# Loading the latent part's weights and first rows during the last chunk's local attention, in SBUF that the projections have left

### Which function is being tuned?

```python
local  = local_attention(heads(q), heads(k), heads(v))        # window 128, 16 heads of 64
pooled = x.reshape(B, 64, 256, D).mean(axis=2)                # 64 latent tokens
rq = x @ rq_w;  rk, rv = split(pooled @ rkv_w)                # 4 latent heads of 64
lat_out = softmax(mask(rq @ rk.T / 8)) @ rv
remote  = lat_out @ rout_w + rout_b
gate    = sigmoid(local @ gl_w + remote @ gr_w)
y = layernorm(x + (gate * local + (1 - gate) * remote) @ out_w + out_b)
y1 = y
out = layernorm(y1 + shared_out(y1) + routed_experts(y1))     # shared: silu(y1 @ sg) * (y1 @ su) @ sd
```

### What does the change do?

The tiles of `p0` get fixed addresses in place of those that the allocator gave, so that the tiles of `p1` that are loaded first lie on tiles of `p0` that are dead by then. `outw` lies on `xfm`, `routw` on `rqw`, `gu` on `qkvw` (all free once the last projection is done), `localre` on `q_sb`, `outbrep` on `ring`; `xres` lies where nothing of `p0` is. The loads are issued from the queues of `p0`. The GpSimd queue issues `routw`, `outw` and the three groups of `gu` after its last ring load, once the last projection is done. The SyncE queue issues the two residual tiles `xres` after the last transpose, the local rows of chunk 0 after chunk 2's store, `outbrep` after the last pooled rows, and the local rows of chunk 1 after the last scores, ahead of the last store. The block still ends with the wait for all four stores.

```diff
@@ -93,6 +93,16 @@
     k.s_wb, k.s_sdb = k.sem("wb_cast"), k.sem("sdb_cast")
     k.lg_mm = k.sem("lg_mm")
     k.s_y1st = [k.sem(f"y1st{i}") for i in range(2)]
+    k.s_outb = k.sem("outb_ld")
+    k.s_lre = [k.sem(f"lre{i}") for i in range(2)]
+    k.s_xres = [k.sem(f"xres{i}") for i in range(2)]
+    AT = lambda n, s, dt, off: nc.alloc_sbuf_tensor_at(n, s, dt, offset=off)
+    k.gu = AT("gu", [128, 16, 2, 8, 128], BF16, GU_OFF)
+    k.outw = AT("outw", [128, 8, 1024], BF16, W0)
+    k.localre = AT("localre", [128, 2, 8, 512], BF16, W0 + 16 * KB)
+    k.routw = AT("routw", [128, 2, 1024], BF16, W0 + 60 * KB)
+    k.outbrep = AT("outbrep", [128, 1024], F32, W0 + 64 * KB)
+    k.xres = AT("xres", [128, 2, 1024], F32, HST_OFF)
     return k
 
 
...
@@ -143,25 +153,27 @@
     c0 = ExitStack()
     S = lambda n, s, dt: c0.enter_context(nc.sbuf_tensor(n, s, dt))
     PS = lambda n, s, dt: c0.enter_context(nc.psum_tensor(n, s, dt))
-    qkvw = S("qkvw", [128, 3, 8, 1024], BF16)
-    rqw = S("rqw", [128, 8, 256], BF16)
-    xown = S("xown", [128, 4, 1024], BF16)
+    AT = lambda n, s, dt, kb: nc.alloc_sbuf_tensor_at(n, s, dt, offset=W0 + kb * KB)
+    qkvw = AT("qkvw", [128, 3, 8, 1024], BF16, 80)
+    rqw = AT("rqw", [128, 8, 256], BF16, 60)
+    xown = AT("xown", [128, 4, 1024], BF16, 168)
     rkvw = xown[:].rearrange("p a (b m) -> p (a b) m", m=512)
-    xfm = [S(f"xfm{i}", [128, 8, 512], BF16) for i in range(2)]
-    q_sb = [S(f"q_sb{i}", [128, 8, 512], BF16) for i in range(2)]
-    k_bd = [S(f"k_bd{i}", [128, 8, 2, 640], BF16) for i in range(2)]
-    v_sb = [S(f"v_sb{i}", [128, 5, 1024], BF16) for i in range(2)]
+    xfm = [AT(f"xfm{i}", [128, 8, 512], BF16, 8 * i) for i in range(2)]
+    q_sb = [AT(f"q_sb{i}", [128, 8, 512], BF16, 16 + 8 * i) for i in range(2)]
+    k_bd = [AT(f"k_bd{i}", [128, 8, 2, 640], BF16, (128, 40)[i]) for i in range(2)]
+    v_sb = [AT(f"v_sb{i}", [128, 5, 1024], BF16, (158, 148)[i]) for i in range(2)]
     xhalo = v_sb[1][:, 1, :]
     xfmh = v_sb[1][:, 2, :].rearrange("p (n m) -> p n m", n=8)
-    local_sb = S("local_sb", [128, 8, 512], BF16)
-    ring = S("ring", [128, RN, 2, 1024], BF16)
-    p_b = S("p_b", [128, 2, 512], BF16)
-    pn_b = S("pn_b", [128, 3, 512], BF16)
-    pT_b = S("pT_b", [128, 2, 512], BF16)
+    local_sb = AT("local_sb", [128, 8, 512], BF16, 32)
+    ring = AT("ring", [128, RN, 2, 1024], BF16, 64)
+    p_b = AT("p_b", [128, 2, 512], BF16, 184)
+    pn_b = AT("pn_b", [128, 3, 512], BF16, 186)
+    pT_b = AT("pT_b", [128, 2, 512], BF16, 189)
     mn_sb = S("mn_sb", [128, 4, 2], F32)
     ssum = S("ssum", [128, 4, 2], F32)
     rvv = S("rvv", [128, 4, 2], F32)
-    pooledlm = S("pooledlm", [128, 512], BF16)
+    pooledlm = AT("pooledlm", [128, 512], BF16, 191)
+    assert nc.sbuf_base <= W0
     ps_pool = PS("ps_pool", [128, 512], F32)
     ps_pr = [PS(f"ps_pr{i}", [128, 512], F32) for i in range(2)]
     ps_sc = [PS(f"ps_sc{i}", [128, 512], F32) for i in range(2)]
@@ -230,6 +242,12 @@
                     e.wait_ge(pool_mm, j - RN + 1)
                 e.dma_start(out=ring[:, j % RN], in_=R3(d["x_all"])[:, j:j + 65:64, :]
                             ).then_inc(s_ring[j % RN], 16)
+        e.wait_ge(pr_mm, pr_base(4))
+        e.dma_start(out=k.routw[:], in_=R3(d["rout_w"])).then_inc(k.s_routw, 16)
+        e.dma_start(out=k.outw[:], in_=R3(d["out_w"])).then_inc(k.s_outw, 16)
+        for i, (j0, j1) in enumerate(GU_GROUPS[:3]):
+            e.dma_start(out=k.gu[:, j0:j1].rearrange("p j a b x -> p j (a b x)"),
+                        in_=d["gu_in"][:, j0:j1]).then_inc(k.s_gu[i], 16)
 
     def sync_p0(e):
         for nm_, _ in CONSTS_SP + CONSTS_SP0:
@@ -256,8 +274,18 @@
         turn(2)
         store(0)
         turn(3)
-        for c in range(1, 4):
+        for T in range(2):
+            e.dma_start(out=k.xres[:, T, :], in_=d["x_own"][T * 128:(T + 1) * 128, :]
+                        ).then_inc(k.s_xres[T], 16)
+        for c in range(1, 3):
             store(c)
+        e.wait_ge(sc_mm, 96)
+        e.dma_start(out=k.localre[:, 0], in_=d["local_sp"][:, :, 0:512]).then_inc(k.s_lre[0], 16)
+        e.wait_ge(pool_mm, 64)
+        e.dma_start(out=k.outbrep[:], in_=d["outbrep_in"]).then_inc(k.s_outb, 16)
+        e.wait_ge(sc_mm, 128)
+        e.dma_start(out=k.localre[:, 1], in_=d["local_sp"][:, :, 512:1024]).then_inc(k.s_lre[1], 16)
+        store(3)
         e.wait_ge(k.s_locsp, 64)
 
     def tensor_p0(e):
...
@@ -645,23 +673,18 @@
 def phase1(k):
     nc, d, t = k.nc, k.d, k.t
     AT = lambda n, s, dt, off: nc.alloc_sbuf_tensor_at(n, s, dt, offset=off)
-    k.gu = AT("gu", [128, 16, 2, 8, 128], BF16, GU_OFF)
     k.y1fm = AT("y1fm", [128, 8, 2048], BF16, Y1FM_OFF)
     k.ps_lg = k.ctx.enter_context(nc.psum_tensor("ps_lg", [128, 512], F32))
     c1 = ExitStack()
     S = lambda n, s, dt: c1.enter_context(nc.sbuf_tensor(n, s, dt))
     PS = lambda n, s, dt: c1.enter_context(nc.psum_tensor(n, s, dt))
-    outw = AT("outw", [128, 8, 1024], BF16, W0)
-    localre = AT("localre", [128, 2, 8, 512], BF16, W0 + 16 * KB)
+    outw, localre, routw, outbrep, xres = k.outw, k.localre, k.routw, k.outbrep, k.xres
     remote = AT("remote", [128, 8, 512], BF16, W0 + 32 * KB)
     mixed = [AT("mixed0", [128, 8, 512], BF16, W0 + 40 * KB), AT("mixed1", [128, 8, 512], BF16, GU_OFF + 56 * KB)]
-    xres = AT("xres", [128, 2, 1024], F32, HST_OFF)
     y0b = AT("y0b", [128, 2, 1024], F32, HST_OFF + 8 * KB)
     C = W0 + 48 * KB
     y1f = AT("y1f", [128, 2, 1024], F32, C)
-    outbrep = AT("outbrep", [128, 1024], F32, C + 8 * KB)
-    routw = AT("routw", [128, 2, 1024], BF16, C + 12 * KB)
-    lsc = AT("lsc", [128, 2, 8, 64], F32, C + 16 * KB)
+    lsc = AT("lsc", [128, 2, 8, 64], F32, C + 8 * KB)
     pm_sb = AT("pm_sb", [128, 2, 512], F32, C + 20 * KB)
     lpn = AT("lpn", [128, 2, 8, 64], BF16, C + 24 * KB)
     lpT = AT("lpT", [128, 2, 512], BF16, C + 26 * KB)
...
@@ -714,11 +735,6 @@
     tr_y1 = lambda T: TR_ORDER.index(("y", T))
 
     def gpsimd_p1(e):
-        e.dma_start(out=routw[:], in_=R3(d["rout_w"])).then_inc(k.s_routw, 16)
-        e.dma_start(out=outw[:], in_=R3(d["out_w"])).then_inc(k.s_outw, 16)
-        for i, (j0, j1) in enumerate(GU_GROUPS[:3]):
-            e.dma_start(out=k.gu[:, j0:j1].rearrange("p j a b x -> p j (a b x)"),
-                        in_=d["gu_in"][:, j0:j1]).then_inc(k.s_gu[i], 16)
         e.wait_ge(s_outb, 16)
         for T in range(16):
             e.wait_ge(s_xres[T % 2], 16 * (T // 2 + 1))
@@ -736,20 +752,13 @@
 
     def sync_p1(e):
         def load_local(c):
-            if c >= 2:
-                e.wait_ge(mix, 8 * (c - 1))
+            e.wait_ge(mix, 8 * (c - 1))
             e.dma_start(out=localre[:, c % 2], in_=d["local_sp"][:, :, c * 512:(c + 1) * 512]
                         ).then_inc(s_lre[c % 2], 16)
 
         def load_x(T):
             e.dma_start(out=xres[:, T % 2, :], in_=d["x_own"][T * 128:(T + 1) * 128, :]
                         ).then_inc(s_xres[T % 2], 16)
-
-        load_local(0)
-        e.dma_start(out=outbrep[:], in_=d["outbrep_in"]).then_inc(s_outb, 16)
-        load_x(0)
-        load_x(1)
-        load_local(1)
 
         for T in range(16):
             if T in (2, 6):
```

More of the change, by code:

```diff
@@ L684, in phase1 @@
     ps_out = [PS(f"ps_out{i}", [128, 512], F32) for i in range(2)]
-    s_outb = k.sem("outb_ld")
-    s_lre = [k.sem(f"lre{i}") for i in range(2)]
-    s_xres = [k.sem(f"xres{i}") for i in range(2)]
+    s_outb, s_lre, s_xres = k.s_outb, k.s_lre, k.s_xres
     gen_act, gen_dve = k.sem("gen_act"), k.sem("gen_dve")
```

### Where does the old version spend its time?

How to read it: one execution, slowest core, us unless ns; L and a number is a source line. 1 busy time by engine, 2 the same in 40 slices (tenths; PEclk the granted TensorE clock), 3 DMA queues, 4 the chain that set the end, 5 groups by cost and what they waited for, 6 DMA issues and landing times. The chain is left out here.

```text
span 1500.0 us, 23659 instructions; the slowest of 8 cores (1468.6 to 1500.0 us)
## 1 busy us (share of the span) xinstructions
PE 1150.8 (77%) x6506; PEld 540.9 (36%) x6631; DVE 767.3 (51%) x1683; ACT 560.4 (37%) x1271; POOL 271.9 (18%) x305
## 2 busy tenths in 40 slices
PE   5588898998663563695878899986999997686673
PEld 2334344444231121232333344443555543332231
DVE  4237567667574616365374366512333332256867
ACT  2226355464453142342634211133555553211212
POOL 3001111011100102011011202021222221065310
PEclk9899999999796775797999999997999998798987
DMA  9999969685814998367477799869666788889995
GB/s 144 159 117 128 115 114 154 113 129 92 149 29 116 183 159 164 95 162 141 103 171 169 132 172 205 161 158 320 217 239 234 232 217 174 326 259 319 334 345 215
DMA packets 139818, 268.56 MB, mean 179 GB/s; under 512 B 23648, under 2 KB 77664, under 8 KB 138672
## 3 DMA queue, kind: packets, MB, share of 16 engines
q0 software_dynamic: 61584, 141.30, 52.7%
q1 hardware_dynamic: 78112, 125.74, 27.4%
HBM read 275.90 MB, written 91.75 MB: 245 GB/s over the span
## 5 line engine op out<-in xcount | busy, mean ns | idle before, releaser
L469 ACT ACTIVATE p_b<-ps_sc,mn_sb 128x256 bf16<-128x256 f32 x256 | 119.0, 470 | 147.8 <-DVE mn_sb L562 147.8
L1470 PE MATMUL ps<-wxs,xT 128*128 x610 | 153.7, 393 | 7.1 <-DMA wxs<-wb_sp 4.5
L1542 PE MATMUL ps<-sdw,hsr 128*128 128x512 bf16 x502 | 125.2, 410 | 38.7 <-DVE y1r L1812 36.9
L285 PE MATMUL ps_pr<-xfm,qkvw 128*128 128x512 bf16 x498 | 122.3, 392 | 7.0 <-DMA qkvw<-qkv_w 5.2
L1316 POOL DMA_INDIRECT xr<-y1b_sp,tok x79 | 74.8, 947 | 280.7 <-PE tr L1479 220.1
L1790 DVE TENSOR_TENSOR h<-sg,ps 128x256 bf16<-128x256 bf16 x79 | 33.3, 421 | 169.9 <-ACT sg L1566 169.9
L562 DVE TENSOR_REDUCE mn_sb<-ps_sc 128x2 f32<-128x512 f32 x128 | 88.0, 688 | 62.9 <-PE ps_sc L350 61.2
L1470 PE MATMUL ps<-wxs,hT 128*128 x304 | 85.1, 398 | 31.2 <-DVE yb L1804 27.1
L231 POOL DMA_DIRECT2D ring<-x_all x64 | 45.0, 706 | 314.8 <-PE ps_pool L278 302.4
L1817 DVE SCALAR_TENSOR_TENSOR y1r<-cg,wk,y1r 128x1024 f32<-128x1024 f32 x64 | 82.2, 1284 | 37.2 <-DMA cg<-ys_sp,slotu 33.0
L1542 PEld LDWEIGHTS ps<-sdw,hsr 128*128 128x128 bf16 x512 | 52.4, 104 | 111.9 <-issue 62.5
(11 more groups left out here) (228 smaller groups left out, 1926.2 us busy)
## 6 DMA issues: line engine op xcount, KB each, us to landing
ys_sp<-yb SPq DMA_DIRECT2D x79, 512.0 KB, 3.9
ring<-x_all POOLq DMA_DIRECT2D x64, 512.0 KB, 7.6
wb_sp<-wx_in POOLq DMA_DIRECT2D x16, 768.0 KB, 9.4
wxs<-wx_in POOLq DMA_DIRECT2D x12, 768.0 KB, 41.0
xres<-x_own SPq DMA_DIRECT2D x16, 512.0 KB, 8.9
y_sp<-y1f SPq DMA_DIRECT2D x16, 512.0 KB, 5.5
hsr<-hs_sp SPq DMA_DIRECT2D x16, 512.0 KB, 14.4
y1r<-y_sp SPq DMA_DIRECT2D x16, 512.0 KB, 11.3
```

The lines of the kernel that those rows point to most:

```text
L285: i = e.matmul(out, lhs(kk), rhs(kk), start=(kk == 0), stop=(kk == 7))
L469: a = e.activation(out=p_b[:, G % 2, hh * 256:(hh + 1) * 256], in_=ps_sc[G % 2][:, hh * 256:(hh + 1) * 256], func=AF.Exp, bias=mn_sb[:, G ...
L1470: m = e.matmul(out, x, wxs[at // 512][:, bass.DynSlice(off, 512)], start=start, stop=stop)
L1542: m = e.matmul(psd[T % 2][nh][:], hsr[:, T % 4, c, :], sdw[:, c, nh * 512:(nh + 1) * 512], start=(c == 0), stop=(c == 15))
```

### What were the times without the change?

| what | value |
|---|---|
| time, median of 3 runs (lowest to highest) | 1494.41 us (1494.35 to 1498.35) |
| span of the profiled execution, slowest core | 1500.0 us |
| spans of the 8 cores | 1468.6 to 1500.0 us |
| mean granted TensorE clock, the two dies | 0.890 and 0.892 |
| busy: PE, DVE, ACT, POOL | 1150.8 (77%), 767.3 (51%), 560.4 (37%), 271.9 (18%) us |
| GpSimd's (software) DMA queue | 141.30 MB, 52.7% of 16 engines' span |
| SyncE's (hardware) DMA queue | 125.74 MB, 27.4% of 16 engines' span |
| `p0` on this core | to about 471 us |
| first mixed stage of `p1` on this core | about 515 to 598 us |

### What was expected?

The prediction took transfers, not an engine, to bound the kernel where the change acts. Gains of 5.6, 14 and 4 us less a 7 us cost gave about 17 us, hence 1478 us, between 1462 and 1492 eight times in ten.

### Did it help?

The edit hardly moved the run time (+0.44%).

The changed kernel takes 1502.54 us (median of 22 runs) against 1495.19 us for the kernel before (22 runs). The ratio is 1.0044 with a 95% interval of 1.0028 to 1.0061, so the change makes the kernel slower by 0.44%, about 6.6 us. The forecast was 1478 us.

A forecast was written before the change was run, and what follows sets the result against it.

The forecast's parts named there:

- The DMA engines are idle from about 411 to 471 us, the moved loads fit there, and they end near 472 us: Before the latent part: 8.65 MB of moved loads at 161 GB/s take an estimated 54 us, filling the nearly idle DMA time.
- The last store meets their tail and lands 7 us later: End of the first block: the last local-row store meets the moved loads, so the latent part starts 7 us later.
- Nothing else is added: Whole kernel: the 7 us later last store is the only cost counted; later stages and experts keep their work.
- The wait for the latent output weight (`routw`) is worth 5.6 us: Latent part: TensorE's 5.57 us wait for this weight goes, counted as minus 5.6 us.
- The first mixed stage gains 14 us on two residual waits and 4 us more: Tiles 2 and 3: earlier residual sums save 5 and 9 us; less traffic at 500 to 600 us saves about 4.
- The stage gains because the shared weights leave it: First mixed stage: residual rows of tiles 2 and 3 queue behind the shared weights; 14 us claimed for ending those waits.
- The strongest way to the other side: Block's end: last store shares queues with shared weights, barrier 25 us later, stage gains only 20; about 1499 us; slower 0.07.

### Why was the prediction wrong?

The main cause of the measured 0.44% loss: the loads that were moved keep the DMA engines full from the last pooling loads until after the last store of local rows, and the first block ends only when that store has landed. From attention iteration 96, the first of the last chunk, to the start of the latent part it takes 100.1 us in the changed kernel and 86.2 us before (means of the eight cores): 13.9 us are lost, while only about 11 us are regained afterwards. So two steps of the prediction failed: it put the cost ahead of the latent part at 7 us and left out the pooling loads, and it put the gain behind it at about 24 us. With three moves taken out (the shared gate and up weights loaded late again, the last store issued ahead of chunk 1's rows, chunk 0's rows loaded after the last pooled rows) and the rest left early, the latent part starts after 87.3 us, 9 of the 11 us stay regained, and the kernel takes 0.9938 (0.9902 to 0.9974) of the time before.

Point by point:

- *The DMA engines are idle from about 411 to 471 us, the moved loads fit there, and they end near 472 us.* The end was right: the last group of the shared weights lands near 474 us on the slowest core. The gap was read too long. On the core that was read it goes from about 418 us, when the last pooling load has landed, to 464 us, when the last store is issued, some 46 us. The moved casting loads are 8704 KB, 8.9 MB as the profile counts and not 8.65, and at 161 GB/s that is an estimated 55 us. They do not fit ahead of the last store.
- *The last store meets their tail and lands 7 us later.* Right, 8.2 us in the mean of the cores. With the store issued ahead of the 1 MB of chunk 1's rows it is 5.0 us; with the shared weights loaded late it is 0.1 us, although that 1 MB is still ahead of it.
- *Nothing else is added.* This step failed, for the sum has no such term. The change also puts a 1 MB load of chunk 0's rows beside the last loads of the pooling ring (the buffers of rows to be pooled), which TensorE waits for in program order between its attention steps. Iterations 96 to 112 took 47.2 us instead of 41.6, and 42.2 us with this one load moved behind the ring. The DMA engines were full already from about 387 us up to the gap, and the sum looked at the gap alone.
- *The wait for the latent output weight (`routw`) is worth 5.6 us.* Mis-sized: 2.5 us in the mean. The 5.6 us were read on the slowest core; the stretch from the first latent scores to the first remote row was 12.7 to 18.4 us over the cores before, on three of them 12.7 us, and is 12.7 or 12.8 us on all of them now.
- *The first mixed stage gains 14 us on two residual waits and 4 us more.* Mis-sized, and the largest miss: 7.9 us in the mean. On the core whose rows the sum used, the two waits gave what was forecast: from VectorE's last residual sum of tile 1 to its first of tile 3 it took 44.7 us before and 29.9 us after, 14.8 us less. That core had the longest stage of the eight; in their mean the two waits gave 10.6 us (41.7 to 31.1). The 4 us more did not come: the rest of the stage was 2.7 us longer in the mean. The whole stage went from 77.7 to 62.4 us on that core, and from 65.4 to 75.8 us down to 62.0 to 68.6 on the others.
- *The stage gains because the shared weights leave it.* Wrong. With the shared weights loaded in the latent block again and everything else early, the stage took 63.9 us. What it needs is that the backlog is gone when the residual of tile 2 is asked for, at 503 to 520 us, and for that it is enough to take the two output weights (`routw`, `outw`) and 3.5 MB of rows and bias out of it. Moving the shared weights too, half of the bytes that were moved, brought nothing more and cost the store.
- *The strongest way to the other side was a late last store and a small gain.* The direction was right; its price (a store 25 us late, a gain of 20 us, 1499 us) was not. It took a store only 8.2 us late, 5.6 us at the ring, and a gain of 11 us.

The sum as measured is plus 5.6 and plus 8.2, minus 2.5, 7.9 and 0.7 us (the next stage), with 0.3 us of small terms: 3.0 us slower, where the forecast had 17 faster. The runs show 6.6 us (4.2 to 9.1). The other 3.6 us are open: they are in no stretch of the one profiled execution of each kernel. The record shows why these traces can hide a part. The spans of the eight cores of the kernel before have a mean of 1487.1 us in its profiled execution, but 1477.0 us in 18 runs on record; the changed kernel has 1487.8 us in its profiled execution and 1489.6 us in 17 runs. So the profiled execution of the kernel before is some 10 us longer than is usual in the mean of its cores, and the loss in that mean is about 12.6 us, twice that of the slowest core. Which stretch holds the rest is not shown. The new addresses alone measured 0.9987 (0.9954 to 1.0020) and do not account for it.

Two further runs point to one backlog and not two separate waits. With chunk 0's rows moved behind the ring, the 5.0 us saved there came back as 6.5 us ahead of the latent part, and the kernel took 1.0058 of the time before. With the wait for the stores moved from the block's end to the first remote row, the latent part started 12.9 us sooner, but the store then landed 23 to 27 us after its issue, beside two casts of expert weights that GpSimd had issued sooner, and the kernel took 1.0029 of the time before. The casts are the likely reason; no run took them away.

### What carries over to other kernels?

A gap in the DMA engines can be filled up to the next transfer that something waits for: add up what is issued ahead of and beside that transfer, in every queue, and keep large loads with distant users (here 6 MB that are first used two stages later) behind it. Take the waits that a sum rests on from all cores, for here the core that was read, the slowest, had longer ones than the mean. And before moving all the loads of a congested start, ask how much has to leave it before the first real wait disappears; here half of the bytes did it, and the other half brought no gain and held up the store.

### What did the runs show of the hardware?

- The last 1 MB store from SyncE's queue landed in 4.7 to 6.5 us over the eight cores with little beside it. Beside 8.9 MB of casting loads from GpSimd's queue it took 9.7 to 11.1 us, and 12.7 to 15.9 us with 1 MB ahead of it in its own queue as well. With two casts within HBM beside it too it took 23.1 to 27.4 us. A queue other than that of the loads gave the store no precedence. This agrees with the round-robin between queues that the Trainium skill, "DMA: Bandwidth & Descriptors", section "Queues, rings and completion order", describes.
- The same 2048 KB group of the shared weights landed in 12.6 to 18.8 us when it was the first of the casting loads (two kernels), in 37.4 to 40.0 us behind `routw` and `outw` in the changed kernel, and in 43.2 to 48.0 us behind those and beside 3.5 MB on the other queue, as before the change.
